# Cross attention of four batches as one unrolled block with three batches in flight, its norm inside, and GpSimd multiplying by the temperatures

## The chip, the cores and the metric

One NeuronCore of one Trainium2 chip runs the whole program. The time is the device time of one execution in microseconds (us). PE is TensorE, DVE is VectorE, ACT is ScalarE, POOL is GpSimd, and SP (SyncE) issues most of the DMAs.

## What is computed

Four batches of 512 tokens by 256 features pass through a gated cross attention (16 heads of 16, a context of 64 tokens), whose softmax runs twice: once plain, to give each head three features of its scores, and once at the temperature that a small network makes of them. Then come a layer norm and six layers of local attention and feed-forward.

```python
Q, K, V = heads(layernorm(x) @ Wq.T + bq), heads(ctx @ Wk.T + bk), heads(ctx @ Wv.T + bv)
qk = einsum('bhqd,bhkd->bhqk', Q, K)
scores = qk / sqrt(16)
probs = softmax(scores)
feats = stack([scores.mean((-2, -1)), scores.max(-1).mean(-1), var(probs, ddof=1).mean(-1)])
t = exp(clip(w3 @ gelu(w2 @ gelu(w1 @ feats + b1) + b2) + b3, log(0.1), log(10)))
attn = softmax(qk / (2 * t))
x = x + tanh(g_xattn) * ((attn @ V) @ Wo.T + bo)
out = x + tanh(g_ffn) * stack_of_six_layers(layernorm(x))
```

## The kernel before

`build` runs four parts, each a block of its own in which every engine has a queue of instructions that it takes in order, held together by semaphores: `cross_attention`, `norm_between`, `stack` (the six layers) and `final`.

**cross_attention.** SP issues 20 loads on one semaphore and all engines wait for all of them (`all_loaded`). Then PE, ACT and DVE each run a loop over the four batches, one batch after the other. The stream `x` lies as features by tokens. A batch goes through these steps, four tiles of 128 queries each (a tile has 16 heads by 64 context tokens, so 128x1024 elements):

- the norm: mean by matmul (L286), `xc` = x less mean (DVE L429), squares (ACT L370), variance by matmul (L302), Ln and Exp (ACT L372, L374), product (DVE L448);
- keys, values and queries (PE L291, L297, L307; ACT L367, L377; DVE L426 to L446), with `kbd` and `vbd` as block-diagonal forms of keys and values;
- the means of the scores (PE L317, DVE L450), and for each tile the scores (PE L323 into the two banks `sc`), their maximum (DVE L455) and the scores less maximum into `dm` (DVE L457), where all four tiles of the batch stay (the tensor `oT`);
- for each tile the plain softmax's variance: Exp (ACT L384), sum (DVE L463), the mean and reciprocal of the sums (L465, L466), exponentials less their mean (DVE L468), squares (ACT L389), sum (DVE L474), and two small products (L476, L478) into `feats`;
- the mean of the features over the tokens (PE L330) and the small network (DVE L489 to L493, ACT L391, PE L334, ACT L393, PE L336, DVE L495 to L499), which needs the Gelu table on ACT and back;
- for each tile `dm` times the temperature (DVE L503), Exp (ACT L402), sum, reciprocal, a clamp and the normalised weights (DVE L509, L511, L514, L518), eight transposes (PE L342) and the copy out (ACT L406);
- weights times values (PE L349, ACT L410), the output projection (PE L354) and the update of `x` (DVE L522, L525). SP then copies x to DRAM (`kept`, L248).

Beside this POOL makes the two parts (high and low) of the stack's projection weights: 36 times it waits for a chunk (SP load L226), casts it (L269) and subtracts (L271), and SP writes 30 of the results to DRAM (L230). No other engine of the block waits for these, except that SP's copies of x stand behind them in its queue, and POOL does nothing else.

**norm_between.** A block of its own: the layer norm of x, two batches at a time (PE L546, DVE L576, ACT L561, PE L552, ACT L564 and L566, DVE L580), and one memset on POOL.

**stack** is written out by a hand-made order of steps and isn't touched.

Of the kernel before, what the change touches and what calls it, by code (L numbers as in the profile page):

```python
# [73 lines left out]
def build(nc, a):  # L74
    with ExitStack() as ctx:
# [79 lines left out]
        v.feats = v.wx[:, 3360:3360 + TILES * 3 * XH].rearrange("p (t f h) -> p t f h", t=TILES, f=3)  # L155
        v.sums = [v.wx[:, o:o + 4 * XH].rearrange("p (n h) -> p n h", n=4) for o in (3600, 3092)]
# [4 lines left out]
        v.kbd = v.kT[:, 0, :, :].rearrange("p a b -> p (a b)").rearrange("p (m h c) -> p m h c", m=KC, h=8)  # L161
        v.vbd = v.pT[:, :, :].rearrange("p a b -> p (a b)").rearrange("p (r n) -> p r n", r=8)
        v.dm = v.oT[:, :, :].rearrange("p a b -> p (a b)").rearrange("p (t h c) -> p t h c", t=TILES, h=XH)
        def two(u, w):
            return [z.rearrange("p a b -> p (a b)").rearrange("p (h c) -> p h c", h=XH) for z in (u, w)]
        v.ex, v.ey, v.at = two(v.probs[:], v.qk[:, 2:4, :]), two(v.qk[:, 0:2, :], v.rot_b[:]), two(v.v_odd[:, 0:1, :], v.v_odd[:, 1:2, :])
# [5 lines left out]
        norm_between(nc, a, sig, v)  # L172
# [6 lines left out]
def cross_attention(nc, a, sig, v):  # L179
    x, pj, tr, av, sc = v.x, v.pj, v.tr, v.av, v.sc  # L180
    loaded = sig("a_loaded")
    setup = sig("a_setup")
# [7 lines left out]
    e_ready, esum_ready, em_ready, e2_ready = sig("a_e", TILES), sig("a_esum", 2 * TILES), sig("a_em", TILES), sig("a_e2", TILES)  # L190
    f_step, f_ready, f_full = sig("a_fstep", 2 * TILES), sig("a_f", TILES), sig("a_ffull")
    h_step, h1_in, h1_ready, h2_full, h2_ready = sig("a_hstep", 2), sig("a_h1in"), sig("a_h1"), sig("a_h2full"), sig("a_h2")
    t_full, t_step, t_in, t_ready, t_half = sig("a_tfull"), sig("a_tstep"), sig("a_tin"), sig("a_t"), sig("a_thalf")
    ds_ready, p_ready, r_step, at_ready = sig("a_ds", TILES), sig("a_p", TILES), sig("a_rstep", 3 * TILES), sig("a_at", TILES)
    at_full, atT_ready = sig("a_atfull", TILES), sig("a_atT", 2 * TILES)
    o_full, o_ready, y_full, y_step, x_ready = sig("a_ofull", 2), sig("a_o", 2), sig("a_yfull", 2), sig("a_ystep", 2), sig("a_x", 2)
    kept = sig("a_kept", 16 * KC)
# [3 lines left out]
    loads = [  # L201
        (x[:, :, :, 1:ROW], a["xT"]), (v.mean_w[:], a["mean_w"]), (v.ident[:], a["ident"]), (v.mask, a["mask"]),
        (v.ctxT, a["ctxT"]), (v.bmask, a["bmask"]), (v.cols, a["cols"]), (v.mlp, a["mlp"]),
        (v.w3_col, a["w3"]), (v.rotary[:], a["rotary"]),
        (v.xw[0], a["Wq"]), (v.xw[1], a["Wk"]), (v.xw[2], a["Wv"]), (v.xw[3], a["Wo_x"]),
        (v.gates[:, 0:1], a["g_xattn"].partition_broadcast(P)), (v.gates[:, 1:2], a["g_ffn"].partition_broadcast(P)),
        (v.bv_row, a["bv"].partition_broadcast(P)), (v.b3_col, a["b3"].partition_broadcast(P)),
        (v.qk_scale[:], a["qk_scale"][0:1, :].rearrange("l n -> (l n)").partition_broadcast(P)),
    ]

    def all_loaded(eng):
        eng.wait_ge(loaded.sem, 16 * (len(loads) + 1))

    with nc.Block() as block:
        @block.sync
        def _(sp):
            for k in range(KC):
                sp.dma_start(x[:, k, :, 1:ROW], a["xT"][:, k, :, :]).then_inc(loaded.sem, 16)
            for dst, src in loads[1:]:
                sp.dma_start(dst, src).then_inc(loaded.sem, 16)  # L220
            all_loaded(sp)

            def load_whole(layer, c):
                sp.dma_start(v.whole[c % 2], a["Wqkv"][bass.ds(layer, 1), :, COLUMN[c]:COLUMN[c] + 512]  # L226
                             .rearrange("l (k p) n -> p (l k) n", p=P)).then_inc(whole_in[c % 2].sem, 16)
            def parts_to_dram(n, c):
                sp.wait_ge(parts_ready.sem, parts_ready.at(n - 1, c + 1))
                sp.dma_start(a["parts"][bass.ds(n, 1), c].rearrange("l p n -> p (l n)"),  # L230
                             v.wqkv[:, c].rearrange("p a k n -> p (a k n)").bitcast(F32)).then_inc(parts_out[c].sem, 16)
            load_whole(1, 0)
            load_whole(1, 1)
            with sp.Fori(1, DEPTH - 1) as n:
                for c in range(CHUNKS):
                    parts_to_dram(n, c)
                    load_whole(n + (c + 2) // CHUNKS, (c + 2) % CHUNKS)
            for c in range(CHUNKS):
                parts_to_dram(DEPTH - 1, c)
                load_whole(0 if c + 2 >= CHUNKS else DEPTH - 1, (c + 2) % CHUNKS)  # L240
            for c in range(CHUNKS - 2):
                sp.wait_ge(parts_ready.sem, parts_ready.at(DEPTH - 1, c + 1))
                load_whole(0, c + 2)

            with sp.Fori(0, B) as b:
                sp.wait_ge(x_ready.sem, x_ready.at(b, 2))
                for k in range(KC):
                    sp.dma_start(a["kept"][:, k, bass.ds(b, 1), :].rearrange("p b s -> p (b s)"),  # L248
                                 x[:, k, bass.ds(b, 1), 1:ROW].rearrange("p b s -> p (b s)")).then_inc(kept.sem, 16)
# [5 lines left out]
        def _(pool):  # L255
# [16 lines left out]
            for c in range(CHUNKS):  # L272
                split(0, c, True)
# [308 lines left out]

# [640 lines left out]
```

## Time and profile before

| | us |
|---|---|
| median of 3 runs (lowest, highest) | 3303.68 (3296.36, 3305.57) |
| the profiled execution | 3302.24 |
| its span, first to last instruction | 3300.5 |
| PE busy in the span | 3042.7 (92%) |
| DVE busy | 1979.9 (60%) |
| ACT busy | 2018.8 (61%) |
| POOL busy | 1336.7 (40%) |

The profiled execution's own time is its span and 1.7 us around it. Busy time leaves out waits, register, branch and DMA-issuing instructions. A row of a group of instructions gives the line, the engine, the operation, what it writes from what, and the count; then its busy time, the mean of one, and the idle time of the engine before them with what ended it. Every fp32 matmul shows as two records.

### The profile page before, as it was taken

The page shows a single profiled execution, that of the slowest core. Times are in us where ns is not written, and L with a number is a line of the kernel's source. Part 1 is how long each engine was busy: PE and PEld are TensorE (multiplying, and loading weights), DVE is VectorE, ACT ScalarE, POOL GpSimd, SP SyncE. Part 2 cuts the span into 40 slices and gives each one's busy share as a digit, 9 for nine tenths or more (in the row PEclk, how much of TensorE's full clock was granted, in tenths as well). Part 3 has the DMA queues.
Part 4 walks back from the last instruction along what each step waited for, and adds up shares of the span by engine and source line. Part 5 has one row for each costly group of instructions (what it writes and reads, how often), then busy time and mean ns, then how long its engine had stood idle before and what let it go on. Part 6 is the DMA issues. An engine that isn't in the chain of part 4 may idle for free. (4 is left out here: it accounts for less than half of the span.)

```text
span 3300.5 us, 61897 instructions
## 1 busy us (share of the span) xinstructions
PE 3042.7 (92%) x22720; PEld 1934.0 (59%) x22720; DVE 1979.9 (60%) x3416; ACT 2018.8 (61%) x5498; POOL 1336.7 (40%) x1426
## 2 busy tenths in 40 slices
PE   3545579999999999999999999999999999999997
PEld 1222256666666666666666666666666666666663
DVE  5566557565666665656666555656666656566652
ACT  2223256766776676676677667667766766766770
POOL 5730035444444444434444444444444444344430
PEclk7666689999999999999999999999999999999999
DMA  8820010000201000100002010002010001000001
GB/s 287 297 95 6 6 40 1 1 1 3 78 1 40 1 3 27 52 12 29 2 3 78 1 40 1 1 3 78 1 40 1 3 27 52 12 29 1 1 1 51
DMA packets 37793, 116.41 MB, mean 35 GB/s; under 512 B 4164, under 2 KB 15616, under 8 KB 29312
## 3 DMA queue, kind: packets, MB, share of 16 engines
q1 hardware_dynamic: 37504, 112.56, 9.8%
q8 instruction: 181, 2.97, 0.4%
q14 instruction: 108, 0.88, 0.1%
HBM read 76.90 MB, written 35.65 MB: 34 GB/s over the span
## 5 line engine op out<-in xcount | busy, mean ns | idle before, releaser
L876 PE MATMUL pj<-wqkv,xs 128*128 128x512 f32 x3456 | 954.7, 417 | 16.4 <-POOL xs L833 16.4
L837 POOL TENSOR_TENSOR qk<-qk,rot_b 128x512 f32<-128x512 f32 x384 | 491.1, 1279 | 1049.1 <-DVE qk L1075 1042.8
L876 PEld LDWEIGHTS pj<-wqkv,xs 128*128 128x128 f32 x3456 | 627.8, 190 | 206.0 <-issue 68.3
L1025 ACT ACTIVATE probs<-sc,nb,rn 128x128 f32<-128x128 f32 x1536 | 680.9, 461 | 34.7 <-DVE nb L1090 33.6
L960 PE MATMUL pj<-xc,ffw 128*128 128x512 f32 x1056 | 498.2, 599 | 3.7 <-DVE xc L1118 3.7
L992 ACT ACTIVATE sq<-pj 128x512 f32<-128x512 f32 x384 | 230.0, 599 | 372.5 <-PE pj L876 372.5
L849 POOL TENSOR_TENSOR probs<-probs,rs 128x512 f32<-128x512 f32 x384 | 397.6, 1041 | 107.6 <-DVE rs L1098 107.5
L844 POOL TENSOR_TENSOR qk<-qk,rn 128x512 f32<-128x512 f32 x192 | 199.3, 1043 | 418.3 <-ACT rn L1009 418.3
L1072 DVE TENSOR_TENSOR rot_b<-pj,table 128x512 f32<-128x512 f32 x384 | 260.6, 679 | 170.0 <-ACT sq L992 168.6
L1087 DVE TENSOR_REDUCE mx<-sc 128x8 f32<-128x1024 f32 x192 | 234.6, 1222 | 197.0 <-PE sc L910 194.8
L940 PE MATMUL pj<-oT,ffw 128*128 128x512 f32 x768 | 337.5, 592 | 0.8 <-DVE oT L1103 0.8
L1025 ACT ACTIVATION_READ_ACCUMULATOR probs<-sc,nb,rn 128x1 f32 x1536 | 319.9, 208 | 0.0
L1094 DVE COPY pT<-tr 128x512 f32<-128x512 f32 x384 | 262.1, 683 | 74.2 <-PE tr L917 38.6
L960 PEld LDWEIGHTS pj<-xc,ffw 128*128 128x128 f32 x1056 | 184.7, 191 | 153.8 <-issue 143.4
L967 PE MATMUL pj<-hid,ffw 128*128 128x512 f32 (+1 forms) x576 | 265.2, 605 | 1.6 <-DVE hid L1124 1.6
L1075 DVE TENSOR_TENSOR qk<-pj,table 128x512 f32<-128x512 f32 x384 | 261.2, 680 | 0.0
L1079 DVE TENSOR_REDUCE ss<-sq 128x8 f32<-128x512 f32 x384 | 259.3, 675 | 0.0
L982 ACT ACT_TABLE_LOAD x185 | 237.4, 1283 | 3.3
L887 PE MATMUL tr<-ident,qk 128*128 128x128 f32 x1536 | 237.7, 280 | 1.5 <-POOL qk L837 0.9
L917 PE MATMUL tr<-ident,probs 128*128 128x128 f32 x1536 | 236.8, 277 | 1.3 <-POOL probs L849 1.3
L940 PEld LDWEIGHTS pj<-oT,ffw 128*128 128x128 f32 x768 | 142.2, 190 | 162.1 <-issue 161.2
L1124 DVE SCALAR_TENSOR_TENSOR hid<-pj,small,gate 128x512 f32<-128x512 f32 x144 | 107.5, 747 | 190.6 <-PE pj L960 140.2
(162 smaller groups left out, 4323.5 us busy)
## 6 DMA issues: line engine op xcount, KB each, us to landing
parts<-wqkv SPq DMA_DIRECT2D x30, 1024.0 KB, 4.9
wqkv<-parts SPq DMA_DIRECT2D x30, 1024.0 KB, 5.5
ffw<-in_Wqkv SPq DMA_DIRECT2D x36, 512.0 KB, 5.7
ffw<-in_W SPq DMA_DIRECT2D x12, 704.0 KB
ffw<-in_Wo SPq DMA_DIRECT2D x6, 1024.0 KB
ffw<-in_W SPq DMA_DIRECT2D x6, 640.0 KB
x<-in_xT SPq DMA_DIRECT2D x2, 1024.0 KB, 6.5
kept<-x SPq DMA_DIRECT2D x8, 256.0 KB, 2.1
```

The source lines that it names most:

```text
L837: pool.tensor_tensor(v.qk[:, c, :], v.qk[:, c, :], v.rot_b[:, c % 2, :], ALU.add).then_inc(sum_ready.sem, 1)
L849: pool.tensor_tensor(p3, p3, bcast(v.rs[:, c, :].unsqueeze(2), (P, 4, P)), ALU.mult).then_inc(pn_ready.sem, 1)
L876: mm = pe.matmul(pj[slot][:], v.xs[:, t % 2, xp, k, :], v.wqkv[:, c, wp, k, :], start=(n == 0 and k == 0), stop=(n == 2 and k == KC - 1))
L887: mm = pe.transpose(tr[slot][:, n * P:(n + 1) * P], v.qk[:, c, n * P:(n + 1) * P], v.ident[:])
L940: mm = pe.matmul(pj[slot][:], v.wo[:, n, c * P:(c + 1) * P], v.oT[:, n, :], start=(n == 0), stop=(n == PAIRS - 1))
L960: mm = pe.matmul(pj[slot][:], v.w1[:, k, col:col + P], v.xc[:, k, :], start=(k == 0), stop=(k == KC - 1))
L967: mm = pe.matmul(pj[slot][:], v.w2[0:r, n, c * P:(c + 1) * P], v.hid[0:r, n, :], start=(n == 0), stop=(n == HC - 1))
L1025: x = act.activation(v.probs[:, c % 2, n * P:(n + 1) * P], sc[:, e, pair * P:(pair + 1) * P], ACT.Exp, bias=v.nb[:, m, e, pair:pair + 1], ...
L1072: dve.tensor_tensor(v.rot_b[:, c % 2, :].rearrange("p (h e d) -> p h e d", h=8, e=2), swapped, bcast(sin.rearrange("p t (e d) -> p t e d", ...
L1075: dve.tensor_tensor(v.qk[:, c, :].rearrange("p (h d) -> p h d", h=8), bank.rearrange("p (h d) -> p h d", h=8), bcast(cos, (P, 8, DH)), ALU ...
L1079: dve.tensor_reduce(v.ss[:, 8 * c:8 * c + 8], v.sq[:, c % 2, :].rearrange("p (h d) -> p h d", h=8), AX.X, ALU.add).then_inc(ss_ready.sem, 1)
L1094: dve.tensor_copy(v.pT[:, c % 2, :], tr[slot][:]).then_inc(pT_ready.sem, 1)
```

## The change

`norm_between` is gone as a block. `cross_attention` is written out without a loop, in rounds j = 0 to 5. In round j each engine's queue mixes the steps of three batches: the scores and features of batch j (A), the temperature and weights of batch j-1 (S2), and the output, the update and the next norm of batch j-2 (C). At the end of round j batch j+1 is normed. Buffers that were one per batch become two or a ring of six tiles (`dm`). The loads have three semaphores. POOL multiplies `dm` by the inverse temperatures between its splits, and the factor 0.5 goes into ACT's Exp. The variance is taken from the sum of squares, less 1/64, for all four tiles at once. ACT issues the copies of x to DRAM. Cut to its core:

```diff
-        norm_between(nc, a, sig, v)
+    first = [(x[:, k, 0, 1:ROW], a["xT"][:, k, 0, :]) for k in range(KC)] + [(v.mean_w[:], a["mean_w"]),
+             (v.gates[:, 0:1], a["g_xattn"].partition_broadcast(P)), (v.gates[:, 1:2], a["g_ffn"].partition_broadcast(P))]
+    following = [(v.ctxT, a["ctxT"]), (v.xw[1], a["Wk"]), (v.cols, a["cols"]), (v.bmask, a["bmask"]), (v.xw[0], a["Wq"]),
+                 (v.xw[2], a["Wv"]), (v.bv_row, a["bv"].partition_broadcast(P))]
+    rest = [(v.mlp, a["mlp"]), (v.w3_col, a["w3"]), (v.b3_col, a["b3"].partition_broadcast(P)), (v.ident[:], a["ident"]),
+            (v.mask, a["mask"]), (x[:, 0, 1:B, 1:ROW], a["xT"][:, 0, 1:B, :]), (x[:, 1, 1:B, 1:ROW], a["xT"][:, 1, 1:B, :]),
+            (v.xw[3], a["Wo_x"]), (v.rotary[:], a["rotary"]),
+            (v.qk_scale[:], a["qk_scale"][0:1, :].rearrange("l n -> (l n)").partition_broadcast(P))]
+    RING = 6
+    dm = [heads(v.oT[:, 2 * t:2 * t + 2, :]) for t in range(TILES)] + [heads(v.table[:]), heads(spare[:])]
...
-            with sp.Fori(0, B) as b:
-                sp.wait_ge(x_ready.sem, x_ready.at(b, 2))
-                for k in range(KC):
-                    sp.dma_start(a["kept"][:, k, bass.ds(b, 1), :].rearrange("p b s -> p (b s)"),
...
+            def by_temperature(b, t):
+                pool.wait_ge(e_ready.sem, e_ready.at(b, t + 1))
+                d = dm[(b * TILES + t) % RING]
+                pool.tensor_tensor(d, d, bcast(v.temp.unsqueeze(2), (P, XH, CTX)), ALU.mult).then_inc(ds_ready.sem, 1)
+            for b in range(B):
+                head = 8 if b == 0 else 2
+                for u in range(done, done + head):
+                    split(u)
+                done += head
+                pool.wait_ge(t_ready.sem, t_ready.at(b, 1))
+                for t in range(TILES):
+                    by_temperature(b, t)
+                    more = 2 if t % 2 == 0 else 1
+                    if b == B - 1:
+                        more = 1 if t == 0 else 0
+                    for u in range(done, done + more):
+                        split(u)
+                    done += more
...
+            pe.wait_ge(setup.sem, setup.at(0, 1))
+            mean(0)
+            keys(0)
+            variance(0)
+            for j in range(B + 2):
+                A, S2, C = j < B, 0 <= j - 1 < B, 0 <= j - 2 < B
+                if A:
+                    queries(j)
+                if S2:
+                    features(j - 1)
+                if C:
+                    attended(j - 2)
+                if A:
+                    score_means(j)
+                if S2:
+                    hidden(j - 1)
+                if A:
+                    scores(j, 0)
+                if S2:
+                    temperature(j - 1)
+                if C:
+                    output(j - 2)
+                if A:
+                    values(j)
+                    scores(j, 1)
+                if C:
+                    next_mean(j - 2)
+                    next_variance(j - 2)
+                for t in range(TILES):
+                    if A and t + 2 < TILES:
+                        scores(j, t + 2)
+                    if t == 0 and j + 1 < B:
+                        mean(j + 1)
+                        keys(j + 1)
+                    if S2:
+                        turned(j - 1, t)
+                    if t == 2 and j + 1 < B:
+                        variance(j + 1)
...
+            def tempered(b, t):
...
+                act.activation(at[t % 2], dm[n % RING], ACT.Exp, scale=0.5).then_inc(p_ready.sem, 1)
+            def next_squares(b):
+                act.wait_ge(x_ready.sem, x_ready.at(b, 2))
+                for k in range(KC):
+                    act.dma_start(a["kept"][:, k, b, :], xrow(b, k)).then_inc(kept.sem, 16)
+                act.wait_ge(nxc_ready.sem, nxc_ready.at(b, 2))
+                act.activation(sq2, xc2, ACT.Square).then_inc(nsq_ready.sem, 1)
...
+                if A:
+                    squared(j, 0)
+                    exponential(j, 1)
+                if C:
+                    next_squares(j - 2)
+                    next_deviation(j - 2)
+                for t in range(TILES):
+                    if S2:
+                        tempered(j - 1, t)
+                        if t > 0:
+                            turned(j - 1, t - 1)
+                    if A and t + 1 < TILES:
+                        squared(j, t + 1)
+                    if A and t + 2 < TILES:
+                        exponential(j, t + 2)
+                    if j + 1 < B:
+                        if t == 1:
+                            keys(j + 1)
+                        if t == 2:
+                            squares(j + 1)
+                        if t == 3:
+                            deviation(j + 1)
...
-                    dve.tensor_tensor(e, e, bcast(sums[:, 1, :].unsqueeze(2), (P, XH, CTX)), ALU.subtract).then_inc(em_ready.sem, 1)
...
-                        dve.tensor_tensor(v.dm[:, t, :, :], v.dm[:, t, :, :], bcast(v.temp.unsqueeze(2), (P, XH, CTX)), ALU.mult).then_inc(ds_ready.sem, 1)
...
+            for j in range(B + 2):
+                A, S2, C = j < B, 0 <= j - 1 < B, 0 <= j - 2 < B
+                if S2:
+                    hidden(j - 1)
+                if A:
+                    less_maximum(j, 0)
+                    score_means(j)
...
+                if S2:
+                    temperature(j - 1)
+                if C:
+                    updated(j - 2)
+                if A:
+                    values(j)
+                    less_maximum(j, 1)
+                if C:
+                    next_centred(j - 2)
+                for t in range(TILES):
+                    if A:
+                        summed(j, t)
+                    if S2:
+                        normalised(j - 1, t)
+                    if A and t + 2 < TILES:
+                        less_maximum(j, t + 2)
+                    if C and t == 0:
+                        next_normed(j - 2)
+                    if A:
+                        squares_summed(j, t)
+                    if j + 1 < B:
+                        if t == 0:
+                            twice(j + 1)
+                        if t == 1:
+                            centred(j + 1)
+                        if t == 2:
+                            keys(j + 1)
+                if A:
+                    variances(j)
+                if j + 1 < B:
+                    normed(j + 1)
```

The bodies of the other steps are those of before with the buffers named above: `less_maximum` is L455 and L457, `summed` L463, `squares_summed` L474, `normalised` L509 to L518, `turned` L342 and L406, `attended` L349 and L410, `output` L354, `updated` L522 and L525, `features` L330, `hidden` and `temperature` the small network, `exponential` L384, `squared` L389, `tempered` L402; `next_mean` to `next_normed` are the steps of `norm_between` for one batch.

## Rows read from the trace of the kernel before

**Rows 1.** Windows: each stretch's length, busy time by engine, TensorE's granted clock, DMA share, GB/s
```profile
0.00:16.50 16.50, 0.00 (x0) 0.00 (x0) 0.00 (x0) 1.48 (x2) 1.30 (x9) 1.00 0.84 281
16.50:119.20 102.70, 49.31 (x128) 25.56 (x129) 66.74 (x84) 26.79 (x36) 71.09 (x39) 0.68 0.85 287
119.20:227.90 108.70, 54.18 (x131) 26.75 (x130) 71.05 (x81) 25.73 (x34) 63.48 (x34) 0.62 0.60 197
227.90:316.30 88.40, 49.98 (x130) 25.25 (x129) 52.07 (x80) 25.61 (x34) 0.00 (x0) 0.67 0.02 6
316.30:407.00 90.70, 50.56 (x129) 25.35 (x127) 53.61 (x83) 25.61 (x34) 0.00 (x0) 0.66 0.02 6
407.00:434.90 27.90, 17.85 (x32) 6.96 (x32) 10.23 (x16) 10.80 (x14) 0.95 (x1) 0.87 0.05 19
434.90:3300.50 2865.60, 2820.81 (x22176) 1824.14 (x22176) 1726.16 (x3074) 1902.79 (x5346) 1199.84 (x1344) 0.99 0.06 21
```

**Rows 2.** Waits of the fourth batch (316.3 to 407): total, times, longest
```profile
DVE hid L522 <- PE sc L354: 16.4, 3, 16.1
...
DVE ffw L450 <- PE pj L317: 8.1, 1, 8.1
...
DVE ffw L455 <- PE sc L323: 5.7, 3, 3.0
```

**Rows 3.** Groups of DVE instructions, third and fourth batch (227.9 to 407)
```profile
L455 DVE TENSOR_REDUCE ffw<-sc 128x16 f32<-128x1024 f32 x8 | 9.8, 1224 | 12.3 <-PE sc L323 12.3
...
L503 DVE TENSOR_TENSOR oT<-oT,ffw 128x1024 f32<-128x1024 f32 x8 | 9.6, 1220 | 0.1
...
L518 DVE SCALAR_TENSOR_TENSOR v_odd<-qk,ffw 128x1024 f32<-128x1024 f32 x4 | 4.9, 1225 | 0.1
...
L514 DVE TENSOR_SCALAR ffw<-ffw 128x16 f32<-128x16 f32 x8 | 1.4, 175 | 0.3
```

**Rows 4.** Timeline: start, duration in us, instructions merged
```profile
39.09 1.96 PE L323 MATMUL sc<-kT,qT 128*128 128x512 f32 x4
...
106.53 8.86 PE L349 MATMUL pj<-v_even,pT 128*128 128x512 f32 x16 [1.18 <-ACT v_even L406]
...
116.08 3.70 PE L354 MATMUL sc<-hid,ffw 128*128 128x512 f32 x8 [0.69 <-ACT hid L410]
...
322.78 0.69 ACT L372 ACTIVATE gate<-pj,eps 128x512 f32<-128x512 f32 x1 [2.08 <-PE pj L302]
...
325.44 5.20 PE L307 MATMUL pj<-xc,ffw 128*128 128x512 f32 x8 [2.70 <-DVE xc L448]
...
331.51 1.95 PE L317 MATMUL pj<-ffw,qT 128*128 128x8 f32 x16 [0.86 <-ACT qT L377]
...
407.04 0.89 SPq L248 DMA_DIRECT2D kept<-x  x2
...
410.54 5.32 PE L546 MATMUL pj<-x,mean_w 128*128 x8 [5.27 <-PEq L214]
...
420.13 1.30 DVE L580 TENSOR_TENSOR x<-xc,gate 128x512 f32 x2 [2.84 <-ACT gate L566]
```

**Rows 5.** Groups of ACT and POOL instructions, up to 435 us
```profile
L271 POOL TENSOR_TENSOR wqkv<-ffw,wqkv 128x1024 fp32r<-128x1024 f32 x36 | 92.3, 2565 | 2.9
...
L269 POOL CAST wqkv<-ffw 128x1024 fp32r<-128x1024 f32 x36 | 42.5, 1179 | 62.9 <-DMA ffw<-in_Wqkv 62.8
...
L384 ACT ACTIVATE probs<-oT 128x1024 f32<-128x1024 f32 x8 | 8.5, 1057 | 37.9 <-DVE oT L457 37.9
```

**Rows 6.** The page's costliest groups: POOL's product of half the size
```profile
L849 POOL TENSOR_TENSOR probs<-probs,rs 128x512 f32<-128x512 f32 x384 | 397.6, 1041 | 107.6 <-DVE rs L1098 107.5
```

**Rows 7.** Groups of DVE instructions, first and second batch (16.5 to 227.9)
```profile
L503 DVE TENSOR_TENSOR oT<-oT,ffw 128x1024 f32<-128x1024 f32 x8 | 15.1, 1908 | 0.1
...
L455 DVE TENSOR_REDUCE ffw<-sc 128x16 f32<-128x1024 f32 x8 | 9.8, 1224 | 12.1 <-PE sc L323 12.1
...
L514 DVE TENSOR_SCALAR ffw<-ffw 128x16 f32<-128x16 f32 x8 | 7.3, 913 | 0.3
```

More of the change, by code:

```diff
@@ L228, in parts_to_dram @@
[L228 to L243, printed above, removed]
-            with sp.Fori(0, B) as b:
-                sp.wait_ge(x_ready.sem, x_ready.at(b, 2))
-                for k in range(KC):
-                    sp.dma_start(a["kept"][:, k, bass.ds(b, 1), :].rearrange("p b s -> p (b s)"),
-                                 x[:, k, bass.ds(b, 1), 1:ROW].rearrange("p b s -> p (b s)")).then_inc(kept.sem, 16)
+            for dst, src in first:
+                sp.dma_start(dst, src).then_inc(first_in.sem, 16)
@@ L278, in _, with mean @@
+            for u in range(done, len(order)):
+                split(u)
+            pool.wait_ge(o_full.sem, o_full.at(B - 1, 2))
+            pool.memset(v.v_even[:, 0, :], 0.0).then_inc(setup.sem, 1)
         @block.tensor
         def _(pe):
-            all_loaded(pe)
-            pe.wait_ge(setup.sem, setup.at(0, 1))
-            with pe.Fori(0, B) as b:
-                def xrow(k):
-                    return x[:, k, bass.ds(b, 1), 1:ROW].rearrange("p b s -> p (b s)")
+            def mean(b):
+                if b == 0:
+                    loaded(pe, first_in, first)
+                if b == 1:
+                    loaded(pe, rest_in, rest)
@@ L296, in _, with variance @@
-                for k in range(KC):
-                    mm = pe.matmul(tr[0][:, 0:D], v.ctx_b[:, k, :, :].rearrange("p e c -> p (e c)"), v.xw[2][:, k, :],
-                                   start=(k == 0), stop=(k == KC - 1))
-                mm.then_inc(v_full.sem, 1)
+            def variance(b):
                 pe.wait_ge(sq_ready.sem, sq_ready.at(b, 1))
@@ new lines, in scores @@
+            def scores(b, t):
+                if t == 0:
+                    pe.wait_ge(kbd_ready.sem, kbd_ready.at(b, 2))
+                if b > 0 or t > 0:
+                    pe.wait_ge(dm_ready.sem, dm_ready.at(b, t))
+                for m in range(KC):
+                    mm = pe.matmul(sc[:, m, :], v.xqT[:, m, t * P:(t + 1) * P],
+                                   kbd[b % 2][:, m, :, :].rearrange("p h c -> p (h c)"), start=True, stop=True)
+                mm.then_inc(s_full.sem, 1)
@@ new lines, in next_squares, with next_deviation @@
+            def next_squares(b):
+                act.wait_ge(x_ready.sem, x_ready.at(b, 2))
+                for k in range(KC):
+                    act.dma_start(a["kept"][:, k, b, :], xrow(b, k)).then_inc(kept.sem, 16)
+                act.wait_ge(nxc_ready.sem, nxc_ready.at(b, 2))
+                act.activation(sq2, xc2, ACT.Square).then_inc(nsq_ready.sem, 1)
+            def next_deviation(b):
+                act.wait_ge(nvar_ready.sem, nvar_ready.at(b, 1))
+                act.activation(std2, tr[1][:], ACT.Ln, bias=v.eps[:]).then_inc(nstd_ready.sem, 1)
+                act.wait_ge(nstd_ready.sem, nstd_ready.at(b, 1))
+                act.activation(std2, std2, ACT.Exp, scale=-0.5).then_inc(nrstd_ready.sem, 1)
```

493 lines of the change are left out of this document (255 added, 238 removed).

## Prediction, written before the changed kernel ran

> **What bounds the kernel now.** I read the windows first. The stack, 434.9 to 3300.5, has PE busy for 2820.8 of 2865.6 us at a granted clock of 0.99 and isn't touched by the change: all there is to win lies in the first 434.9 us [rows 1]. There no engine is full. A batch without POOL's splits beside it takes 88.4 or 90.7 us, with DVE busy for 52.1 or 53.6, PE for 50, ACT for 26; so one batch is a chain that hops between engines, and DVE has the longest share of it. The norm's block takes 27.9 us, the loads 16.5 us at 281 GB/s [rows 1]. The waits of the fourth batch say where DVE stands idle: 16.1 us for the transposes, weights times values and the output projection, 8.1 us for the queries and score means, 5.7 us for scores [rows 2]. Those are what another batch's work can fill.
>
> The first two batches, with splits beside them, took 102.7 and 108.7 us: 211.4 against 179.1 for the other two, 32 us more, and DVE's busy time grew by the same 32 (66.7 + 71.1 against 52.1 + 53.6): its instructions themselves got longer [rows 1]. The rows name them. L514, a 128x16 instruction, takes 913 ns instead of 175, L503 1908 instead of 1220, while the reduction L455 stays at 1224 [rows 3, 7].
>
> **The change, part by part.** The sum is made round by round, by walking the queues in their written order. A round j starts when batch j has its normed x.
>
> *Loads.* Before, all wait for 4.4 MB. Now PE starts on 0.6 MB, at 281 GB/s 2 us of transfer; with some 3.5 us for issue and first bytes, an estimate, 5.7 us instead of 16.5. The norm of batch 0 then takes as long as before, 14 us from the first matmul to the end of L448, since the queries' matmuls followed at once. The 1.2 MB that the keys want comes 4 us after the first set, inside it. Round 0 starts at 19.5 us.
>
> *DVE's work in a batch.* Of 53.6 us go four products L503 (4.9), now POOL's, four subtractions L468 of the same size (4.9), and some twelve instructions of 0.175 us (2); the norm brings in 2.6 (two pairs of the size of L580's, 1.30) [rows 1, 3, 4]. That leaves 44.4, with gaps between instructions 46. Of it A holds 27, S2 13 (four tiles of 1.22 + 0.25 + 0.18 + 1.23), C 5.6.
>
> *Round 0 (A alone).* Queries, ACT's bias, score means and the first scores take 10.5 us (5.2 + 0.7 + 1.95 + 1.96 and gaps) [rows 4]; then DVE's 27 plus 1.2 of set-up, and 5 of waits for scores, since PE refills the banks only when DVE has left them. 43.5 us: round 1 starts at 63.
>
> *Round 1 (A, S2).* Here the scores of tile 0 come 11 us in. Then DVE has A and S2, 39.5 us, with 2 of waits and 3.5 for POOL's last product: 56 us, to 119.
>
> *Round 2 (all three).* PE's queue puts the features (8 records as short as L317's, 1.0) and weights times values (8.9) ahead of the scores: 5.2 + 1.0 + 8.9 + 1.95 + 0.5 + 1.96 = 19.5, say 20 us in which DVE has nearly nothing [rows 4]. Then DVE's 45. Two holes remain. DVE waits 1.2 us for the output projection (3.7 us behind the scores). And the weights of tile 0 wait because ACT stands in its queue at next_squares and next_deviation: x is updated, then mean (2.7, half of the row), subtraction 1.3, square 1.1, variance 2, Ln and Exp 1.4, and only then ACT's Exp for the temperature, 1.1; DVE arrives at that point some 7 us too early [rows 4, 5]. 20 + 45 + 8 = 73 us, to 192. What is late next is DVE itself, with no hole in tiles 1 to 3.
>
> *Round 3* lacks batch 4's norm and keys (4.8): 68, to 260. *Round 4 (S2, C)*: features and weights times values 12, output 4, update 3, norm to Exp 9, temperature 1.1, four tiles of 3 with the last norm product 13.5, last transposes and copy 3: 46, to 306. *Round 5 (C)*: 8.9 + 0.7 + 3.7 and the update 3 make 16.3, and the norm, 410.54 to 421.4 in the trace, 10.9: 27, to 333 [rows 4].
>
> *Moved DMAs.* ACT issues the two copies of x: SP's two took 0.89 us to issue, and here they stand before the square that the chain of round 2 waits for (counted in its 8) [rows 4]. They no longer queue behind SP's split traffic, and the wait before the block's end, 406.8 to 410.5, falls; in its place the last norm product waits for the copy, which has 9 us for it. SP's queue of 66 split transfers is otherwise the same.
>
> *POOL.* 36 splits took 181.9 us, 134.8 busy and 47 waiting after the first load: 5.05 us each [rows 5]. A product of 128x1024 isn't in the trace on POOL; the one of half the size takes 1.04 [rows 6], so 2.1, and with L271's rate (2.57) as the other bound, up to 2.6. In round 2 the temperature is there at 22.5; four products and six splits between them end at 22.5 + 8.4 + 30.3, the last product at 56.5, and ACT asks for it at 57. It just fits, and it is hidden as long as splits keep their 5.05 us. After the last product only 4 splits remain, 20 us beside the 50 left.
>
> *POOL against DVE.* Before, a batch has 37 DVE instructions that read two operands from SBUF or are small ones within it (four each of L503, L468, L518, L514, L465, L476, L478, and nine others): 32 us over 74 of them is 0.43 each, with POOL busy for 134.6 of 211.4 us, 64% [rows 1]. After, some 22 per batch are left, 88 in all, with POOL busy for 135 + 34 of 360 us, 47%: 0.32 each, 28 us. I take 30, since L514 stretched by 0.74 and stays, and L468's like go. Below this the bound is 10 (the small ones fall where POOL is idle), above it 60 (each stretches by L514's 0.74).
>
> What the trace shows is that DVE's instructions with two operands in SBUF, and small ones in SBUF, stretch and that reductions don't [rows 3, 7]. The Trainium skill ("SBUF — State Buffer", Who interferes with whom) says why, and speaks against this change: such a DVE instruction and a GpSimd instruction that reads SBUF lock each other out for a whole instruction. Taken as a rule (each of 88 meets one of 2.4 us half way in 47% of the cases) the term is 50 us instead of 30, and the time 3251.
>
> *Sum.* 333 + 30 + 0.6 into the stack is 363.6 us where 434.9 stood: 71.3 less. Against the profiled execution's 3302.2 that is 3231. That execution lies 1.4 us below the median of the three, well inside their spread, so I make nothing of it. PE's clock was 0.62 to 0.68 in these stages [rows 1]; its rows above are from that mix, and I keep it, since a full round has PE busy for some 60%, hardly more than the 55% now. Fully granted, the 20 us before the scores would be 16 and the whole block some 12 less.
>
> **The rivals.**
>
> *POOL is late* (18%). The products stand behind splits that wait for SP's round trips, and those can stretch. If a split takes 6.3 us (the stretched 3.2 + 1.9, with the wait kept), round 2's last product comes some 7 us after ACT asks for it, and in three rounds about 20 us are lost: 3251. For it: the fit has no slack. Against: with POOL away the loads are ahead, and a split then needs only 3.7.
>
> *The lock by the rule* (8%): 3251, as above.
>
> *Lighter* (13%). The instructions that stretched most, L503, are gone from DVE, and PE warms up. Contention 10 instead of 30, and 10 from the clock: 3201.
>
> *No overlap* (3%): each queue is in order, so a round may take the sum of its chains instead of the longest, and nothing is won but what the ends give: within 0.3% of 3302, which is what a measurement of this kernel can tell from no change.
>
> *Slower* (4%). DVE's queue is the round now, and every one of those 88 instructions stands in it with no slack behind. The gain without contention is 101 us; from 1.15 us per instruction on, over three times the 0.32 above, it is gone. At 1.3 us the contention costs 114, and the time is 3302.2 - 101 + 114 = 3315. For it: single L514s took 0.9 on average already, with nothing else in POOL than splits. Against: the mean over all kinds was 0.43, and POOL now is idle for over half of the block.
>
> *Forecast* (54%): 3231, itself good to 3205 to 3260, from the contention's 10 to 60 us and 3 us per round for the holes.
>
> **The numbers.** Faster by over 0.3% (10 us): forecast, late POOL, the lock and lighter, 93%. Same 3%, slower 4%. The range 3195 to 3265 takes in the first four, and leaves out part of the lighter case and of its like on the other side, no more than 2 in 10.
>
> **What the profile will show.** Right: the stack's first matmul near 364; full rounds of 75 to 82 us with contention, DVE busy for over 60% of them and one idle stretch of about 20 us ahead of the first maximum, ended by the scores; a second, of 5 us or so, before tile 0's sum of the tempered Exp. POOL's products at 2.1 us, 16 of them; L514 at 0.5 us or more in all four batches, L455 at 1.22. ACT with no wait on POOL over 3 us after round 1. Wrong: a block above 400 us or below 330; ACT's L402 successor waiting for POOL in each round (late POOL); PE's clock at 0.9 in the block; or a stack that isn't 2865 us, about which I claim that nothing changes.

## The result and the profile after

The changed kernel takes 3208.4 us (median of four runs, 3207.9 to 3211.3) where the kernel before took 3302.2 (median of four) on the same chip: a ratio of 0.972 [0.970, 0.974], or 94 us less. The forecast was 3231, with a range of 3195 to 3265. The profiled execution took 3208.25, its span 3206.5, with a mean granted clock of 0.966.

The windows of the kernel after, cut at the measured ends of the normed x (L602) and, for the last two rounds, at 260; columns as in [rows 1]:

```profile
0.00:18.40 18.40, 7.95 (x16) 3.02 (x16) 4.54 (x9) 5.66 (x8) 2.15 (x9) 0.86 0.80 262
18.40:60.70 42.30, 25.69 (x61) 12.05 (x61) 27.81 (x41) 12.41 (x15) 27.63 (x16) 0.74 0.85 295
60.70:120.20 59.50, 33.72 (x104) 18.88 (x104) 44.35 (x55) 23.24 (x32) 34.80 (x20) 0.73 0.66 222
120.20:194.80 74.60, 48.79 (x137) 25.12 (x137) 50.05 (x63) 26.82 (x37) 38.10 (x20) 0.75 0.52 180
194.80:260.00 65.20, 41.35 (x112) 21.17 (x112) 40.99 (x48) 23.06 (x30) 37.44 (x20) 0.76 0.48 161
260.00:341.00 81.00, 49.87 (x116) 24.39 (x116) 30.45 (x44) 19.76 (x30) 22.73 (x14) 0.71 0.10 33
341.10:3206.50 2865.40, 2820.94 (x22176) 1824.24 (x22176) 1726.74 (x3074) 1904.05 (x5346) 1202.21 (x1344) 0.99 0.06 21
```

The stack is the 2865 us of [rows 1] to within 0.3, with the same PE time: the whole gain lies ahead of it, where 340.9 us stand in place of 434.9. DVE is busy for 67% of the full round (50.05 of 74.6), where a batch had 59% [rows 1]. The timeline of DVE, the instructions that waited longest in round 2 and at the end (start, duration, what ended the idle time):

```profile
127.55 0.23 DVE L653 TENSOR_SCALAR ffw<-av,ffw 64x16 f32<-64x16 f32 x1 [7.40 <-PE av L372]
...
138.40 1.23 DVE L625 TENSOR_REDUCE features<-sc 128x16 f32<-128x1024 f32 x1 [10.11 <-PE sc L363]
...
157.58 1.22 DVE L668 TENSOR_REDUCE ffw<-v_odd 128x16 f32<-128x1024 f32 x1 [5.79 <-ACT v_odd L503]
...
327.47 0.81 DVE L680 TENSOR_SCALAR hid<-tr,ffw,tanhs 128x512 f32<-128x512 f32 x1 [15.74 <-PE tr L406]
...
341.11 1.23 DVE L1223 TENSOR_TENSOR table<-rotary,qk_scale 128x1024 f32<-128x1024 f32 x1 [0.72 <-SPq L949]
```

A hole is here an idle stretch of DVE. The full round (round 2, with all three batches) has just the two holes of the forecast: 17.5 us (7.40 + 10.11) until the first scores, ended by PE, and 5.8 us until tile 0's tempered weights, ended by ACT. Round 3 repeats both (10.11 at 213.22, 5.52 at 232.12). The wait of 15.74 is batch 4 alone in round 5: the 16.1 us of [rows 2]. In the rounds before, another batch's work stands in part of it; round 4 still has a wait of 9.2 us behind weights times values. The groups of DVE up to 340 us (count, busy time, mean ns of one, idle time before) show what stretched:

```profile
L674 DVE SCALAR_TENSOR_TENSOR v_odd<-v_odd,ffw 128x1024 f32<-128x1024 f32 x16 | 21.9, 1369 | 0.6
L625 DVE TENSOR_REDUCE features<-sc 128x16 f32<-128x1024 f32 x16 | 19.5, 1220 | 39.7 <-PE sc L363 39.5
...
L684 DVE TENSOR_TENSOR x<-x,hid 128x512 f32<-128x512 f32 x8 | 12.1, 1558 | 0.0
L590 DVE TENSOR_TENSOR kT<-ffw 128x512 f32<-128x512 f32 x8 | 10.6, 1361 | 1.7 <-ACT ffw L470 1.7
L672 DVE TENSOR_SCALAR ffw<-ffw 128x16 f32<-128x16 f32 x16 | 10.4, 653 | 0.5
```

The clamp of the sums (L514 before, L672 now) takes 653 ns in the mean instead of 175 (0.99, 0.43, 0.98 and 0.21 us in the four batches); the reduction from PSUM stays at 1220. How much DVE was stretched can be added up from the trace: what each instruction takes beyond the shortest of its kind (the same line of the program and the same shape, in any of the kernels here), where that is over 0.06 us. Up to the stack this is 27.0 us, in 24 instructions, of the 198.2 that DVE is busy; 171.2 are its work alone, where the forecast had 179 (44.4 for each of four batches and 1.2 of set-up). All 24 began while a POOL instruction was running. The timeline of both engines shows one such meeting:

```profile
103.10 2.36 POOL L277 TENSOR_TENSOR wqkv<-ffw,wqkv 128x1024 fp32r<-128x1024 f32 x1
...
104.13 1.36 DVE L672 TENSOR_SCALAR ffw<-ffw 128x16 f32<-128x16 f32 x1
```

The clamp, 0.17 us of work, ends at 105.49, 0.03 us behind POOL's subtraction. The groups of POOL in the same stretch:

```profile
L277 POOL TENSOR_TENSOR wqkv<-ffw,wqkv 128x1024 fp32r<-128x1024 f32 x36 | 89.8, 2495 | 2.9
...
L282 POOL TENSOR_TENSOR oT<-oT,ffw 128x1024 f32<-128x1024 f32 x12 | 23.7, 1980 | 64.2 <-ACT ffw L554 64.2
```

The products of oT wait 64 us for ACT's temperature (L554), the one of round 2 that writes the tensor table 27 more; ACT's tempered Exp is never held up by a late product. POOL is early, not late.

### The profile page after: what moved, and what is told of

The parts are those of the page before. It is cut to its first block and busy times, and to the rows that moved or that the text cites. A ratio compares the mean times of both kernels' runs of the same rounds, so it can differ in the third digit from the quotient of the medians.

```text
span 3206.5 us, 61371 instructions
## 1 busy us (share of the span) xinstructions
PE 3028.3 (94%) x22720; PEld 1928.9 (60%) x22720; DVE 1924.9 (60%) x3332; ACT 2015.1 (63%) x5497; POOL 1365.2 (43%) x1442
## 5 line engine op out<-in xcount | busy, mean ns | idle before, releaser
L1037 PE MATMUL pj<-wqkv,xs 128*128 128x512 f32 x3456 | 954.2, 417 | 16.1 <-POOL xs L994 16.1
```

The source lines that it names most:

```text
L1037: mm = pe.matmul(pj[slot][:], v.xs[:, t % 2, xp, k, :], v.wqkv[:, c, wp, k, :], start=(n == 0 and k == 0), stop=(n == 2 and k == KC - 1))
```

## The experiments

Each was timed beside the kernel before on the same chip. Diffs are cut to their core and are against the changed kernel unless said otherwise. "Stretch" is the sum explained above, up to the stack, from one profiled execution each.

**The products back on DVE.** by_temperature moves from POOL's queue to DVE's: tile 0's ahead of next_centred, the next tile's ahead of normalised.

```diff
-                    by_temperature(b, t)
...
+                if S2:
+                    by_temperature(j - 1, 0)
                 if C:
                     next_centred(j - 2)
```

> The 16 products with the temperatures go back from GpSimd to VectorE, everything else as in the changed kernel (3208). Theory (the round is VectorE's work plus its holes, and GpSimd's products are hidden): 16 x 1.22 = 19.6 us more for VectorE, of which those of tile 0 fall into holes, and a few us less contention, so 10 to 16 us slower: about 3221. Rival (moving the products wins nothing, since GpSimd locks VectorE out for as long as it saves, or is late): within 4 us of 3208, or below.

Measured: 3221.1 us (3218.5 to 3221.6), ratio 0.976 [0.974, 0.977], to the microsecond what the theory gave. The product group of DVE in this kernel's first 351 us:

```profile
L664 DVE TENSOR_TENSOR oT<-oT,ffw 128x1024 f32<-128x1024 f32 x12 | 21.0, 1748 | 0.0
```

The 16 products cost DVE 28.4 us (7.4 of it in the four on other tiles), and the time grows by 13. DVE's busy time up to the stack is 219.3 us, only 21.1 more than after the change, since the rest stretches less with POOL freer (21 us for 27; the clamp 553 ns, for 653); and DVE waits 13.6 us for ACT ahead of its weights' sums, not 20.7, so 7 of it fill such holes, that of round 4 above all. GpSimd's share in the change is worth 13 of the 94 us.

**The norm as a block of its own again.** next_mean, next_variance, next_centred and next_normed leave the rounds, and norm_between of the kernel before follows.

```diff
         cross_attention(nc, a, sig, v)
+        norm_between(nc, a, sig, v)
```

> The next norm leaves the rounds and runs as the block of its own of the kernel before, after the unrolled rounds. Theory: in the rounds the norm costs its VectorE work and the hole that it makes ahead of tile 0's weights: 8.4 and 8.1 us in the two full rounds, 13.7 in round 4, 9.2 in round 5, 39 in all, against 27.9 us for the block of before; so about 11 us faster than the changed kernel: 3197. Rival (the norm inside the rounds is a gain, hidden beside other work): about 15 us or more slower, 3223.

Measured: 3206.0 us (3203.2 to 3208.0), ratio 0.972 [0.970, 0.973]. Two windows of this kernel, a full round and the norm's block:

```profile
116.20:184.90 68.70, 43.33 (x128) 23.06 (x128) 48.07 (x61) 24.56 (x35) 35.88 (x20) 0.77 0.56 191
309.00:336.50 27.50, 17.43 (x32) 6.71 (x32) 10.49 (x17) 10.76 (x14) 0.00 (x0) 0.85 0.05 19
```

The full round is 5.9 us shorter (68.7 against 74.6), and the block costs 27.5 at the end. The two cancel: the norm inside the rounds wins nothing, and without its chain in ACT's queue the second hole is 1.7 us, not 5.8. The rival, that the norm in the rounds pays, falls; the theory's 3197 was missed by 9 us. DVE's stretch is 34 us in this kernel, 7 more than after the change, which is most of the miss if it all lies on the path (not tried).

**One batch after the other, in the new code.** The queues of PE, ACT and DVE get the order of the kernel before, batch by batch, and POOL makes a batch's splits behind its last product; loads, POOL's products and the norm per batch stay.

```diff
                     by_temperature(b, t)
+                for t in range(TILES):
                     more = 2 if t % 2 == 0 else 1
...
-            for j in range(B + 2):
+            for b in range(B):
+                mean(b)
+                keys(b)
...
+            for j in range(0):
```

> The same steps, buffers, loads and norm, but every engine's queue takes one batch after the other, and GpSimd makes its four products in a row before the splits. Theory (overlap of batches brings most of the gain): a batch takes about 94 us with its norm, plus 15 us of contention, block near 395 to 400 us, time about 3265. Rival (most of the gain comes from the early loads, the shorter variance, GpSimd's products and the unrolled code): below 3235.

Measured: 3289.3 us (ten runs, 3282.0 to 3299.9), ratio 0.996 [0.995, 0.997], above both. DVE groups, first two batches (17.6 to 229):

```profile
L712 DVE SCALAR_TENSOR_TENSOR v_odd<-v_odd,ffw 128x1024 f32<-128x1024 f32 x8 | 14.6, 1829 | 0.3
L710 DVE TENSOR_SCALAR ffw<-ffw 128x16 f32<-128x16 f32 x8 | 12.0, 1496 | 0.3
```

So this kernel gives up 81 of the 94 us, and keeps 13. It was 24 us slower than the theory had it, which counted 15 us of contention. The edit moves the splits, too: they now stand behind a batch's last product and run beside DVE's normalisation, and there DVE stretched more than in any other kernel (clamp 1496 ns, product 1829). Its stretch adds up to 38 us: 23 more than the theory's 15, about what is missing, and 11 more than after the change. So the overlap alone is worth some 70 to 81 us; an order without overlap that leaves the splits where they were wasn't tried.

**One wait for all loads.** loaded() waits for the three sets instead of its own.

```diff
-        eng.wait_ge(signal.sem, 16 * len(transfers))
+        for s, t in ((first_in, first), (next_in, following), (rest_in, rest)):
+            eng.wait_ge(s.sem, 16 * len(t))
```

> Every engine waits for all loads again, as before the change. Theory: the first matmul starts at 16 instead of 6 us, nothing hides it, so 9 to 11 us slower: about 3218. Rival (the time won at the start is lost again to waits for later loads or splits): within 4 us of 3208.

Measured: 3219.2 us (3217.9 to 3219.7), ratio 0.975 [0.974, 0.977]: the split loads are worth 11 us, the 16.5 less 5.7 of the forecast.

**Splits that only write.** The two instructions of a split become three memsets of its tiles: the high and low parts of the projection weights of all six layers are left out. GpSimd's products, which read SBUF, stay.

```diff
-                pool.tensor_copy(high, v.whole[u % 2]).then_inc(part_step.sem, 1)
+                pool.memset(high.bitcast(F32), 0.01).then_inc(part_step.sem, 1)
                 pool.wait_ge(part_step.sem, part_step.at(0, 2 * u + 2))
-                pool.tensor_tensor(low, v.whole[u % 2], high, ALU.subtract).then_inc(parts_ready.sem, 1)
+                pool.memset(v.whole[u % 2], 0.0)
+                pool.memset(low.bitcast(F32), 0.0).then_inc(parts_ready.sem, 1)
```

> The cast and the subtraction of each split become three memsets, which write and read nothing (0.95 us each, so 2.9 us instead of 3.4 of GpSimd per split); the waits and transfers stay, and the high and low parts of the stack's projection weights are left out. Theory (a GpSimd instruction that reads SBUF stretches VectorE's instructions with two SBUF operands, 19 us in the block, most of it on VectorE's path): about 13 us faster than the changed kernel, 3195, and the 128x16 clamp back near 0.2 us. Rival (the lock is worth the 50 us of the rule): 3175 or less. Rival (no contention on the path): within 4 us of 3208.

Measured: 3189.2 us (3184.9 to 3191.6), ratio 0.966 [0.964, 0.968]. The stack starts at 316.9. The timeline of DVE in this kernel, the ends of the four normed x (start and duration first), and the window of its full round:

```profile
15.84 1.22 DVE L603 TENSOR_TENSOR xc<-xc,gate 128x1024 f32<-128x1024 f32 x1 [0.73 <-ACT gate L478]
55.31 1.22 DVE L603 TENSOR_TENSOR xc<-xc,gate 128x1024 f32<-128x1024 f32 x1
110.83 1.22 DVE L603 TENSOR_TENSOR xc<-xc,gate 128x1024 f32<-128x1024 f32 x1
178.46 1.22 DVE L603 TENSOR_TENSOR xc<-xc,gate 128x1024 f32<-128x1024 f32 x1
```

```profile
112.10:179.70 67.60, 46.28 (x136) 24.09 (x136) 45.23 (x63) 26.80 (x37) 29.77 (x28) 0.80 0.61 207
```

And the DVE groups up to 316.9:

```profile
L675 DVE SCALAR_TENSOR_TENSOR v_odd<-v_odd,ffw 128x1024 f32<-128x1024 f32 x16 | 19.6, 1225 | 0.5
...
L673 DVE TENSOR_SCALAR ffw<-ffw 128x16 f32<-128x16 f32 x16 | 7.2, 451 | 0.6
L591 DVE TENSOR_TENSOR kT<-ffw 128x512 f32<-128x512 f32 x8 | 5.1, 684 | 1.7 <-ACT ffw L471 1.7
L599 DVE COPY ffw<-ffw 128x256 f32<-128x256 f32 x4 | 3.6, 900 | 0.0
```

DVE's instructions with two SBUF inputs are back at their undisturbed 1225 and 684 (from 1369 and 1361), but for two of the update of x (L685, 893 in the mean, from 1558), which began during one of POOL's products: what stretches them is POOL reading. Six clamps took 0.39 us or more beyond their 0.17; four of them ended with a memset of POOL, the two longest (1.27 and 1.11) with a product. The copy's mean is one instance, beside a product:

```profile
85.60 1.90 POOL L283 TENSOR_TENSOR oT<-oT,ffw 128x1024 f32<-128x1024 f32 x1
...
85.98 2.55 DVE L599 COPY ffw<-ffw 128x256 f32<-128x256 f32 x1
```

The stretch falls from 27 to 10 us. The reading splits cost 19 us by the medians (3208.4 against 3189.2), 23 to 24 by the two profiles (spans 3206.5 and 3183.1, stack at 340.9 and 316.9): all that goes from DVE's busy time goes from the time, and some more.

**The same in the kernel before.** There each split becomes three memsets, in the same way; again the parts of all six layers' projection weights are left out. Here POOL has no products, and only writes. The diff is against the kernel before.

```diff
-                pool.tensor_copy(high, v.whole[c % 2]).then_inc(part_step.sem, 1)
+                pool.memset(high.bitcast(F32), 0.01)
+                pool.memset(v.whole[c % 2], 0.0)
+                pool.memset(low.bitcast(F32), 0.0).then_inc(part_step.sem, 1)
```

> The kernel before with its splits as memsets, as e5 does it for the changed kernel: the high and low parts of the stack's projection weights are left out. Theory (VectorE's instructions with two SBUF inputs lose their stretch, those with one, in SBUF, keep some 60% of it, as in e5): of the 32 us of stretch in the first two batches some 24 go, and all of them are on the path, 3278. Rival (the first two batches are longer for another reason, the loads' and splits' transfers): within 8 us of 3302.

Measured: 3270.3 us (3268.9 to 3274.4), ratio 0.991 [0.989, 0.993]: 30 us less, where the theory had 24. The groups of DVE in its first two batches:

```profile
L505 DVE TENSOR_TENSOR oT<-oT,ffw 128x1024 f32<-128x1024 f32 x8 | 9.6, 1220 | 0.1
...
L516 DVE TENSOR_SCALAR ffw<-ffw 128x16 f32<-128x16 f32 x8 | 2.9, 368 | 0.3
```

The products (L503 before) take 1220 ns, not 1908. The stretch falls from 35 to 7 us, and the time by 30: in a chain of one batch nearly all of it stood on the path. With 30 there and 19 to 24 after, 6 to 11 us of the change's gain are contention that it no longer pays, and the two sums of stretch, 35 and 27, differ by 8. That this is because the four products per batch have left DVE is argued, not tried.

**ACT's first tempered Exp ahead of the second plain one.** Tile 0's temperature no longer queues behind next_deviation.

```diff
                     squared(j, 0)
+                if S2:
+                    tempered(j - 1, 0)
+                if A:
                     exponential(j, 1)
```

> ScalarE takes the tempered Exp of tile 0 before the second tile's plain Exp, instead of behind the next norm's square, Ln and Exp. Theory (the hole of 5.8, 5.5 and 7.3 us ahead of tile 0's weights in rounds 2 to 4 comes from ScalarE's order alone): 15 to 19 us faster than the changed kernel, about 3190. Rival (the next thing is late at once: the transposes, or the last norm product): under 6 us faster, 3203 or more.

Measured: 3203.4 us (3199.2 to 3205.4), ratio 0.970 [0.968, 0.971]: the rival: 5 us for holes of 5.8, 5.5 and 7.3. Timeline of DVE in this kernel, round 2:

```profile
160.87 1.22 DVE L629 TENSOR_REDUCE features<-sc 128x16 f32<-128x1024 f32 x1 [2.87 <-PE sc L363]
```

Half of the hole comes back some instructions later as a wait for scores: PE's queue has them behind next_variance, which waits for ACT. And DVE's stretch is 34 us here, for 27 (see below).

**Weights times values behind the first scores.** As the last, and attended is split in two halves, put around scores(j, 1) on PE, behind scores(j, 0); scores(j, 2) goes ahead of the output projection, ACT takes two more plain tiles ahead of the next norm, and the update of x moves behind tile 0 on DVE.

```diff
                 if C:
-                    output(j - 2)
+                    attended(j - 2, 0)
                 if A:
-                    values(j)
                     scores(j, 1)
                 if C:
+                    attended(j - 2, 1)
+                if A:
+                    values(j)
+                    scores(j, 2)
+                if C:
+                    output(j - 2)
```

> As e6, and weights times values and the output projection stand behind the first scores of the round instead of ahead of them; the next norm moves one tile later. Theory (the hole of 18 us ahead of the first maximum is TensorE's queue order): 5 to 6 us less than e6 in each of two full rounds, about 3178. Rival (the norm and the transposes behind it become late and hold the rounds): no faster than e6, 3190.

Measured: 3197.0 us (3191.8 to 3198.0), ratio 0.968 [0.966, 0.969]: 6 us less than the last, where the theory had 10 to 12 and the rival none. Timeline of DVE in this kernel, round 2, all its waits over 1.7 us:

```profile
125.20 0.23 DVE L663 TENSOR_SCALAR ffw<-av,ffw 64x16 f32<-64x16 f32 x1 [6.60 <-PE av L372]
129.34 1.23 DVE L635 TENSOR_REDUCE features<-sc 128x16 f32<-128x1024 f32 x1 [3.39 <-PE sc L363]
135.01 1.23 DVE L635 TENSOR_REDUCE features<-sc 128x16 f32<-128x1024 f32 x1 [2.70 <-PE sc L363]
139.30 0.98 DVE L625 TENSOR_TENSOR pT<-av,ffw 64x64 f32<-64x64 f32 x4 [1.81 <-PE av L353]
156.08 1.29 DVE L699 TENSOR_TENSOR hid<-x,tr 128x512 f32<-128x512 f32 x2 [2.75 <-PE tr L413]
164.66 1.22 DVE L678 TENSOR_REDUCE ffw<-v_odd 128x16 f32<-128x1024 f32 x1 [6.24 <-ACT v_odd L506]
```

The 17.5 us hole is 12.7 in three parts (6.60, 3.39, 2.70), but the other hole is still there, one tile later: ACT's tempered Exp of tile 1 stands behind next_deviation.

**Two tempered Exps early.** As the last, and tempered(j - 1, 1) too goes ahead of next_squares. The diff is against the last kernel.

```diff
                     squared(j, 1)
+                if S2 and C:
+                    tempered(j - 1, 1)
+                if A and C:
                     exponential(j, 2)
```

> As e7, and ScalarE takes the tempered Exp of tile 1, too, before the next norm's square, Ln and Exp; the last norm product stands one tile later in round 4 as well. Theory (the holes of 6.2 and 6.0 us ahead of tile 1's weights in e7's two full rounds are ScalarE's order again, and the norm's chain can run beside two tiles): 8 to 12 us faster than e7 (3197), about 3187. Rival (the norm's chain only moves its hole, as in e6): 3193 or more.

Measured: 3195.3 us (3191.4 to 3200.8), ratio 0.968 [0.966, 0.969]: the rival. Timeline of DVE, round 2:

```profile
173.25 1.23 DVE L638 TENSOR_REDUCE features<-sc 128x16 f32<-128x1024 f32 x1 [6.95 <-PE sc L363]
```

The hole moved again, from ACT's queue into PE's: the scores of tile 3 stand behind next_mean and next_variance (2.19 us in round 3).

**And the scores of tile 3 ahead of next_mean.** As the last, against which the diff is.

```diff
                     output(j - 2)
+                    if A:
+                        scores(j, 3)
                     next_mean(j - 2)
```

> As e8, and in the two full rounds TensorE takes the scores of tile 3 before the next norm's mean and variance. Theory (the 7.0 and 2.2 us that VectorE waits for those scores in e8 are TensorE's queue order): 5 to 9 us faster than e8 (3195), about 3188. Rival (the hole moves on once more, now to the tempered Exp of tile 2, which needs the transposes behind the norm): 3193 or more.

Measured: 3185.4 us (3182.3 to 3192.2), ratio 0.965 [0.963, 0.966], 10 us less than the last, where the theory had 5 to 9; the wait of 6.95 is gone, and this remains of it:

```profile
175.24 1.22 DVE L683 TENSOR_REDUCE ffw<-v_odd 128x16 f32<-128x1024 f32 x1 [2.43 <-ACT v_odd L508]
```

**The changed kernel again**, on the chip of the last one, unedited.

> The changed kernel itself once more on the same chip as e10, to compare the two there: 3208, within 3 us.

Measured: 3210.4 us (3206.8 to 3213.5), ratio 0.972 [0.971, 0.973]. So the version before it is 25 us faster than the change and 117 faster than the kernel before: it beats both.

The four orders also changed which of DVE's instructions meet GpSimd's, by no one's intent. By their profiles:

| | stretch | DVE idle up to the stack |
|---|---|---|
| the change | 27 | 143 |
| one tempered Exp early | 34 | 134 |
| weights times values later | 20 | 138 |
| two tempered Exps early | 28 | 134 |
| scores of tile 3 first | 26 | 127 |

The first won 9 us of idle time and lost 7 to contention; of the second's gain more than half is less contention; only the last is nearly all queue order.

## Why the prediction was right, and 23 us too slow

- **What bounds it: right.** The overlap of the batches is some 70 to 81 of the 94 us, and the gain lies nowhere but ahead of the stack.
- **Loads: right.** 10.8 us forecast (16.5 less 5.7), 11 measured; round 0 started at 18.4, not 19.5.
- **The walk without contention: too slow, by 20 us.** The forecast's 363.6 us up to the stack were 179 of DVE's work, 30 of contention and 155 of idle time; measured were 171, 27 and 143, which is 340.9. So 8 of the 23 us are DVE's work, 3 contention and 12 idle time. The work was taken from the fourth batch's row, 53.61; by the third's, 52.07 [rows 1], the same subtraction gives 42.9 us a batch, close to the measured 42.5. The full round, 74.6 us, had 42.3 of work, 7.8 of stretch and 24.5 idle, where "20 + 45 + 8" has 45 of work and 28 idle; it lies just below the 75 to 82 forecast for full rounds, and the next, with 68.9, well below.
- **Where the walk lost it.** The kernel with splits that only write, which still has 10 us of stretch, starts round 0 at 17.1 for 19.5; its rounds 0, 1 and 2 take 39.5, 55.5 and 67.6 us for the walk's 43.5, 56 and 73, and all that follows takes 137.2 for 141. DVE is busy for 45.23 us in its full round, the 45 of the forecast only because 3.1 of stretch are in it. Its holes are 6.73 + 10.11 and 4.36 us (17.5 and 5.8 with contention). The 1.2 us for the output projection, counted beside the 7 for ACT's queue, do not show as a hole of their own.
- **Inside the first hole** two errors partly cancel. Weights times values took 7.10 us in the full rounds, not the 8.9 taken from [rows 4] (alone, in rounds 4 and 5, it took 8.95 and 9.83 again); the queries took 6.48 and 6.75, not 5.2. The granted clock was 0.73 to 0.76 in rounds 0 to 3 and 0.71 in the last two, where the forecast kept the 0.62 to 0.68 of before.

The timeline of PE after, at round 2's start, shows the queue that the forecast added up to 19.5, here done in 18.2:

```profile
120.21 6.48 PE L335 MATMUL pj<-xc,ffw 128*128 128x512 f32 x8 [1.50 <-DVE xc L602]
126.52 0.99 PE L372 MATMUL av<-features,mean_w 128*128 128x48 f32 x8
127.34 7.10 PE L399 MATMUL tr<-v_even,pT 128*128 128x512 f32 x16
134.28 1.85 PE L345 MATMUL pj<-ffw,qT 128*128 128x8 f32 x16
136.38 1.98 PE L363 MATMUL sc<-kT,qT 128*128 128x512 f32 x4
```

- **Contention: right, a little dear.** 30 us forecast, 27 in DVE's busy time, 0.31 us for each of the 88 instructions as the forecast's 0.32 had it; taking the splits' reads away removes 17 of them and 19 to 24 us. The kinds were right (reductions untouched), but not "0.5 us or more in all four batches" for L514's successor: 0.43 and 0.21 us in the second and fourth. The Trainium skill ("SBUF — State Buffer", Who interferes with whom) has two-input DVE instructions contend with a GpSimd instruction that reads SBUF and not with one that only writes, and DVE's two-port modes with GpSimd in general: the write-only runs agree (two-input ones at 1225, 1220 and 684 ns beside memsets, clamps still at 368 in the mean). Its lock taken for every meeting had given 50 us; here the measurement, 27, decides. A single meeting cost what that working says, 27.0 us for 24 of them, 1.13 each for the half of 2.4; the count was off, 24 of 88 and not 47%.
- **POOL: right in the main.** The products took 1.90 us alone, 1.98 in the mean of those on oT, for 2.1; none was late, and the 3.5 us that I gave round 1 for the last one did not occur. "Late POOL" is out.
- **Moved DMAs: too cheap in the full rounds, without effect on the sum.** Two issues by ACT took 1.60 us there, for the 0.89 by SP [rows 4], on the chain of the second hole, which came out shorter all the same; in rounds 4 and 5 they took 0.82 and 0.81.
- **The end: right.** From 263.6, where round 3 ends, batch 4's last copy of the weights ends 51.3 us later (3.8 of it stretch) and its norm 25.5 us after that, at 340.4, for 46 and 27.

The time, 3208, lies closer to the rival "lighter" (3201) than to 3231; that rival wanted contention at 10 and 10 us from the clock. Contention was 27, so it isn't what happened in its own terms: the 23 us are 12 of idle time, 8 of DVE's work, which no rival named, and 3 of contention. All three erred to the same side, so nothing cancelled in the sum. How much of the shorter idle time is the clock's was separated by no run.

## To carry to other kernels

Where each engine's queue is in order, walk the queues round by round and ask, of every hole, which instruction stands in front of the one that is wanted: moving it away pays only until the next queue's order shows (5, 11 and 13 us here while the hole moved between ACT's and PE's queues, 25 once both orders agreed). Beside the holes, add up the stretch of every variant: here it moved by up to 7 us either way with the order alone, and hid or feigned as much. A chain put inside a pipelined round (the norm) may cost there what its own block did: here it made the block end 31 us later (340.4 against 309.0), where it costs 27.5 by itself. And moving elementwise work to GpSimd paid 13 us for 16 products although it stretches its neighbour, because DVE was the bound and GpSimd had 91 us of waiting for the temperatures.

## What was not expected of the hardware

- Memsets by GpSimd, which read nothing, still stretch VectorE's small one-input SBUF instructions: in the kernel before, where GpSimd does nothing but memsets, the 128x16 clamp takes 368 ns in the mean for 175, while two-input ones run undisturbed (1220, 1225 and 689 ns). With products among the memsets, four clamps that ended with a memset took 0.57 to 0.87 us.
- The price is the rest of the GpSimd instruction that is met: all 24 stretched VectorE instructions of the changed kernel began inside one, and the clamps end 0.03 to 0.04 us behind it, so a clamp of 0.17 us takes up to 1.52. In turn a subtraction of GpSimd that met a running VectorE instruction took up to 3.42 us for 2.35.
- So it depends on what meets what far more than on GpSimd's busy share: with the splits bunched beside the normalisation, the clamp went to 1496 ns and the product to 1829, over two batches with GpSimd busy for 47% of the time, no more than the 48% of the changed kernel's block, where they took 653 and 1369.
- The same two copies, issued from ScalarE, held its queue for twice as long in rounds 2 and 3 as in rounds 4 and 5:

```profile
224.32 1.60 ACTq L519 DMA_DIRECT2D kept<-x  x2
...
285.00 0.82 ACTq L519 DMA_DIRECT2D kept<-x  x2
```

From SyncE it was 0.89, so the issuing engine is not what makes it slow. In rounds 2 and 3 an Exp of ScalarE (L489) began at the same moment, in rounds 4 and 5 none; whether that is the cause was not tried. By the page's list of DMA issues the copies landed 4.1 us after issue, for 2.1 before. SyncE's transfers of the splits ran beside some of them, which may be part of it.
